# Routed expert blocks: transposed first layers with copied weights, biases on ACT and DVE, 71 blocks

**Trace summary.** The page is one execution under the profiler, slowest core; times in us unless marked ns, Lnnn a source line. Parts: engine busy times, 40 slices in busy tenths (PEclk is TensorE's granted clock), DMA queues, the critical chain, the costliest instruction groups (busy, mean ns, idle before and its releaser), DMA issues. The chain is left out here.

```text
span 2579.9 us, 47888 instructions
## 1 busy us (share of the span) xinstructions
PE 2096.3 (81%) x16968; PEld 1310.4 (51%) x16969; DVE 1623.0 (63%) x2749; ACT 1009.0 (39%) x1885; POOL 453.7 (18%) x612
## 2 busy tenths in 40 slices
PE   2888888679799999996968899999999999643150
PEld 2666666368566666665857633333333333242140
DVE  4666666557443334334654599999999999286922
ACT  2545554332100000002322257777877778410010
POOL 3000000200111111102434111111111111110054
PEclk9999999889899999997989879999999999855585
DMA  2000000551211111113328888755754700210054
GB/s 82 2 0 0 0 0 0 196 221 66 79 41 41 41 41 41 41 37 126 110 73 272 230 60 71 60 46 46 64 37 41 61 2 2 70 49 16 1 162 131
DMA packets 207090, 171.36 MB, mean 66 GB/s; under 512 B 121772, under 2 KB 184920, under 8 KB 204920
## 3 DMA queue, kind: packets, MB, share of 16 engines
q1 hardware_dynamic: 186872, 126.57, 26.2%
q0 software_dynamic: 17792, 26.39, 3.8%
q10 hardware_dynamic: 2304, 16.78, 1.8%
HBM read 105.43 MB, written 63.97 MB: 66 GB/s over the span
## 5 line engine op out<-in xcount | busy, mean ns | idle before, releaser
L1760 DVE TENSOR_REDUCE ga_nmax<-banks 128x1 fp32r<-128x1024 f32 x512 | 620.7, 1220 | 47.1 <-PE banks L1836 45.5
L1791 ACT ACTIVATE ga_probT<-banks 128x512 f32<-128x512 f32 x1024 | 553.4, 598 | 180.3 <-PE banks L1849 133.8
L1836 PE MATMUL banks<-a_ks,a_qs 48*128 48x512 f32 x1024 | 378.6, 457 | 28.1 <-DVE ga_nmax L1760 22.8
L1849 PE MATMUL banks<-a_qs,a_ks 49*128 49x512 f32 x1024 | 375.6, 447 | 0.7 <-ACT ga_probT L1791 0.7
L1865 PE MATMUL banks<-ga_probT,a_v 128*32 128x256 f32 (+1 forms) x3840 | 320.4, 406 | 6.4 <-ACT ga_o L1797 6.4
L1836 PEld LDWEIGHTS banks<-a_ks,a_qs 48*128 48x128 f32 x1024 | 159.4, 193 | 238.1 <-DVE ga_nmax L1760 174.4
L1275 PE MATMUL banks<-m_w,rb_xT 128*128 x576 | 273.8, 598 | 0.0
L1748 POOL DMA_DIRECT2D a_qs<-ga_max_rows x256 | 130.8, 519 | 599.7 <-DVE ga_max_rows L1767 556.4
L1257 ACT ACTIVATE rb_silu<-banks 128x512 f32<-128x512 f32 x72 | 43.0, 597 | 435.0 <-PE banks L1275 435.0
L1088 PE MATMUL banks<-sh_xnT,sh_w 128*128 128x512 f32 x768 | 184.9, 399 | 32.0 <-DVE sh_w L874 30.9
L1088 PEld LDWEIGHTS banks<-sh_xnT,sh_w 128*128 128x128 f32 x768 | 146.4, 193 | 65.1 <-issue 34.9
(11 more groups left out here) (297 smaller groups left out, 3256.6 us busy)
## 6 DMA issues: line engine op xcount, KB each, us to landing
sh_xnT<-xnT_parts ACTq DMA_DIRECT2D x16, 1024.0 KB, 4.9
sorted_out<-rb_yb SPq DMA_DIRECT2D x72, 128.0 KB, 1.7
xnT_parts<-np_parts SPq DMA_DIRECT2D x8, 1024.0 KB, 7.7
m_w<-in_L_ffn_rw_dram SPq DMA_DIRECT2D x2, 4096.0 KB
values<-pg_v SPq DMA_DIRECT2D x16, 512.0 KB, 3.1
a_v<-values SPq DMA_DIRECT2D x16, 512.0 KB, 9.0
a_qs<-queries_rounded SPq DMA_DIRECT2D x28, 256.0 KB, 8.8
a_ks<-keys_rounded SPq DMA_DIRECT2D x28, 256.0 KB, 10.1
```

What stands on the lines that cost most here:

```text
L1760: nc.vector.tensor_reduce(nmax[b % 2][:, at:at + 1], slot[:], axis=AX.X, op=ALU.max, negate=True).then_inc(use_read, 1)
L1791: nc.scalar.activation(probT[k % SETS][2 * h + n][:], b_t[ring_place["weights", w] % RING][:], ACT.Exp, scale=SCALE).then_inc(exp_ready, 1)
L1836: return nc.tensor.matmul(slot[:, HALF * kh:HALF * (kh + 1)], qs[a][rows, n, P * q:P * (q + 1)], ks[a][rows, n, HALF * kh:HALF * (kh + 1)] ...
L1849: nc.tensor.matmul(bank[:], ks[a][rows, 2 * gp + n, P * kt:P * (kt + 1)], qs[a][rows, 2 * gp + n, HALF * hf:HALF * (hf + 1)], start=True, ...
```

**Starting point.**

| what | value |
|---|---|
| time, median of 3 | 2563.13 us (2553.75 to 2564.44) |
| the profiled execution | 2581.78 us, its span 2579.9 us |
| PE busy | 2096.3 us (81%) |
| PE weight loads busy | 1310.4 us (51%) |
| DVE / ACT / GpSimd busy | 1623.0 / 1009.0 / 453.7 us |
| 850 to 1150 us: PE, its loads, DVE, ACT, GpSimd busy | 300.0, 191.7, 118.8, 27.7, 42.5 us |
| granted clock of TensorE there | 1.00 of full speed |

**Computes.**

```python
def _swiglu_stacked(x, w1, b1, w2, b2, w3, b3):      # n: expert, t: token, D = 256, H = 512
    p1 = jnp.einsum('btd,ndh->nbth', x, w1) + b1[:, None, None, :]
    p2 = jnp.einsum('btd,ndh->nbth', x, w2) + b2[:, None, None, :]
    glu = jax.nn.silu(p1) * p2
    return jnp.einsum('nbth,nhd->nbtd', glu, w3) + b3[:, None, None, :]
...
weights, indices = jax.lax.top_k(scores, 2)
routed_all = _swiglu_stacked(x, rw1, rb1, rw2, rb2, rw3, rb3)
routed = sum over the two of weights * routed_all[indices]
shared = _swiglu_stacked(x, sw1, sb1, sw2, sb2, sw3, sb3).mean(axis=0)
return shared + routed
```

**Modification.** The first two layers now have the weights as the held operand and the transposed rows as the streamed one, so that the hidden units come out transposed, and the third layer takes them as they are. For that, ACT copies the block's first weights (128 x 1024 f32) to a fixed tile and DVE the second ones. The biases of the first layers are columns, which ACT's SiLU and DVE's fused operation add; that of the third is added by DVE in its copy out of PSUM. DVE and ACT read the block's expert into a register. The transposes of the product, the one-hot tiles and the bias products are gone. PE's order becomes first layer of block j, transposes of the rows of j+1, third layer of j-1, second layer of j. There are 71 blocks in place of 72.

```diff
...
+        own_w1, own_w2 = sb("own_w1", [P, KD, H]), sb("own_w2", [P, KD, H])
+        own_b = [sb(f"own_b{s}", [P, 2, KH]) for s in range(2)]
...
+            for k, b in enumerate((ins["L0_ffn_rb1"], ins["L0_ffn_rb2"])):
+                sp.dma_start(b_rows[E * KH * k:E * KH * (k + 1)], b.rearrange("e (m p) -> (e m) p", p=P)).then_inc(b_in, 16)
+            sp.dma_start(w3[:], ins["L0_ffn_rw3"].rearrange("e (k p) d -> p e k d", p=P)).then_inc(w_in, 16)
+            sp.dma_start(b3[:], ins["L0_ffn_rb3"].rearrange("(o e) d -> o e d", o=1).broadcast_to([P, E, D])).then_inc(b3_in, 16)
...
         @block.vector
         def _(dve):
-            link = Chain(dve, step)
-            dve.wait_ge(rest_set, ONE + 1)
-            link(nc.vector.tensor_scalar(rest[:], rest[:], float(E), -1.0, ALU.is_ge, ALU.mult))
-
-            link(nc.vector.tensor_scalar(row_e[:], row_at[:], float(E), float(-E), ALU.is_ge, ALU.mult))
-            link(nc.vector.tensor_tensor(row_e[:], row_e[:], row_at[:], ALU.add))
-            dve.wait_ge(b_in, ONE + 16 * 6)
-            link(nc.vector.tensor_copy(b_hi[:], b_all[:]))
-            dve.wait_ge(b_zero, ONE + 1)
-            link(nc.vector.scalar_tensor_tensor(b_parts[0:2 * E], b_hi[:].bitcast(F32), rest[:, 0:1], b_all[:], ALU.mult, ALU.add))
+            def expert(j):
+                return dve.value_load(block_e[0:1, bass.ds(j, 1)], min_val=0, max_val=E - 1)
+
+            def own(s, j, n):
+                if not isinstance(j, int) or j >= 2:
+                    dve.wait_ge(glu_ready, ONE + j - 1)
+                nc.vector.tensor_copy(own_b[s][:], b_cols[:, :, bass.ds(n, 1), :].rearrange("p w o m -> p w (o m)")).then_inc(own_ready, 1)
+
+            def weights_of(j, n):
+                dve.wait_ge(p2_done, ONE + j)
+                nc.vector.tensor_copy(own_w2[:], w2[:, bass.ds(n, 1)].rearrange("p o k h -> p (o k) h")).then_inc(w2_ready, 1)
             def rows_in(s, j):
-
                 dve.wait_ge(xT_done, ONE + j + 1)
-                dve.wait_ge(p2_done, ONE + j - 1)
                 nc.vector.tensor_copy(xT[s][:], b_x[:, 0:D].rearrange("p (k q) -> p k q", k=KD)).then_inc(xT_ready, 1)
-                nc.vector.tensor_scalar(own[s][:], row_e[:], block_f[:, bass.ds(j, 1)], None, ALU.is_equal).then_inc(own_ready, 1)
-
-            def gated(j):
+
+            def out_rows(s, j, n, used):
+                dve.wait_ge(y_done, ONE + j + 1)
+                dve.wait_ge(kept[s], ONE + 16 * used)
+                nc.vector.tensor_tensor(yb[s][:], b_y[:, 0:D], b3[:, bass.ds(n, 1), :].rearrange("p o d -> p (o d)"),
+                                        ALU.add).then_inc(y_ready, 1)
+
+            def gated(s, j):
+                dve.wait_ge(own_ready, ONE + j + 1)
                 dve.wait_ge(silu_ready, ONE + j + 1)
                 dve.wait_ge(p2_done, ONE + j + 1)
-                dve.wait_ge(gluT_done, ONE + j)
-                nc.vector.tensor_tensor(glu[:], b_p2[:], silu[:], ALU.mult).then_inc(glu_ready, 1)
-
-            def gated_T(j):
-                dve.wait_ge(gluT_done, ONE + j + 1)
-                dve.wait_ge(y_done, ONE + j)
-                nc.vector.tensor_scalar(own_out[:], row_e[:], block_f[:, bass.ds(j, 1)], None, ALU.is_equal)
-                nc.vector.tensor_copy(gluT[:], b_g[:].rearrange("p (m q) -> p m q", m=KH)).then_inc(gluT_ready, 1)
-
-            def out_rows(s, j, used):
-                dve.wait_ge(y_done, ONE + j + 1)
-                dve.wait_ge(kept[s], ONE + 16 * used)
-                nc.vector.tensor_copy(yb[s][:], b_y[:, 0:D]).then_inc(y_ready, 1)
-
+                for m in range(KH):
+                    last = nc.vector.scalar_tensor_tensor(gluT[:, m, :], b_p2[:, P * m:P * (m + 1)], own_b[s][:, 1, m:m + 1],
+                                                          silu[:, m, :], ALU.add, ALU.mult)
+                last.then_inc(glu_ready, 1)
+
+            n = expert(0)
+            weights_of(0, n)
+            dve.wait_ge(b_done, ONE + 1)
+            nc.vector.tensor_copy(b_cols[:], b_b[:, 0:2 * E * KH].rearrange("p (w e m) -> p w e m", w=2, e=E)).then_inc(b_ready, 1)
+            dve.wait_ge(b_ready, ONE + 1)
+            own(0, 0, n)
             rows_in(0, 0)
             rows_in(1, 1)
-            gated(0)
-            with dve.Fori(0, NB // 2 - 1) as i:
-                for s in range(2):
-                    j = 2 * i + s + 1
-                    gated_T(j - 1)
-                    rows_in(s, j + 1)
-                    gated(j)
-                    out_rows(s, j - 1, i)
-            gated_T(NB - 2)
-            gated(NB - 1)
-            out_rows(0, NB - 2, NB // 2 - 1)
-            gated_T(NB - 1)
-            out_rows(1, NB - 1, NB // 2 - 1)
+            n = expert(1)
+            own(1, 1, n)
+            gated(0, 0)
+            weights_of(1, n)
+            dve.wait_ge(b3_in, ONE + 16)
+
+            def step(s, j, used):
+                before = expert(j - 1)
+                rows_in(1 - s, j + 1)
+                after = expert(j + 1)
+                own(1 - s, j + 1, after)
+                out_rows(1 - s, j - 1, before, used)
+                gated(s, j)
+                weights_of(j + 1, after)
+
+            with dve.Fori(0, PAIRS - 1) as i:
+                for h in range(2):
+                    step(1 - h, 2 * i + h + 1, i)
+            step(1, NB - 2, PAIRS - 1)
+            out_rows(1, NB - 2, expert(NB - 2), PAIRS - 1)
+            gated(0, NB - 1)
+            out_rows(0, NB - 1, expert(NB - 1), PAIRS)
         @block.scalar
         def _(act):
-            with act.Fori(0, NB) as j:
+            def expert(j):
+                return act.value_load(block_e[0:1, bass.ds(j, 1)], min_val=0, max_val=E - 1)
+
+            def weights_of(j):
+                n = expert(j)
+                act.wait_ge(p1_done, ONE + j)
+                nc.scalar.activation(own_w1[:], w1[:, bass.ds(n, 1)].rearrange("p o k h -> p (o k) h"), ACT.Copy).then_inc(w1_ready, 1)
+
+            def silus(s, j):
+                act.wait_ge(own_ready, ONE + j + 1)
                 act.wait_ge(p1_done, ONE + j + 1)
                 act.wait_ge(glu_ready, ONE + j)
-                nc.scalar.activation(silu[:], b_p1[:], ACT.Silu).then_inc(silu_ready, 1)
+                for m in range(KH):
+                    last = nc.scalar.activation(silu[:, m, :], b_p1[:, P * m:P * (m + 1)], ACT.Silu, bias=own_b[s][:, 0, m:m + 1])
+                last.then_inc(silu_ready, 1)
+
+            weights_of(0)
+            with act.Fori(0, PAIRS) as i:
+                for s in range(2):
+                    silus(s, 2 * i + s)
+                    weights_of(2 * i + s + 1)
+            silus(0, NB - 1)
         @block.tensor
         def _(pe):
@@ -1268,62 +1295,56 @@
                     last = nc.tensor.transpose(b_x[:, P * k:P * (k + 1)], xb[s][:, P * k:P * (k + 1)], g.ident[:])
                 last.then_inc(xT_done, 1)
-            def hidden(s, n, w, at, bank, done):
-                flat = w[:].rearrange("p e k h -> p (e k) h")
-                nc.tensor.matmul(bank[:], own[s][:], b_parts[:, H * at:H * (at + 1)], start=True, stop=False)
-                for k in range(KD):
-                    last = nc.tensor.matmul(bank[:], xT[s][:, k, :], flat[:, bass.ds(n * KD + k, 1), :].rearrange("p o h -> p (o h)"),
-                                            start=False, stop=(k == KD - 1))
+            def hidden(s, w, bank, done):
+                for m in range(KH):
+                    for k in range(KD):
+                        last = nc.tensor.matmul(bank[:, P * m:P * (m + 1)],
+                                                w[:, k, P * m:P * (m + 1)], xT[s][:, k, :],
+                                                start=(k == 0), stop=(k == KD - 1))
                 last.then_inc(done, 1)
-            def first(s, j, n):
-                pe.wait_ge(own_ready, ONE + j + 1)
+            def first(s, j):
+                pe.wait_ge(xT_ready, ONE + j + 1)
+                pe.wait_ge(w1_ready, ONE + j + 1)
                 pe.wait_ge(silu_ready, ONE + j)
-                hidden(s, n, w1, 0, b_p1, p1_done)
-
-            def second(s, j, n):
+                hidden(s, own_w1, b_p1, p1_done)
+
+            def second(s, j):
+                pe.wait_ge(w2_ready, ONE + j + 1)
                 pe.wait_ge(glu_ready, ONE + j)
-                hidden(s, n, w2, 1, b_p2, p2_done)
-
-            def gated_T(j):
-                pe.wait_ge(glu_ready, ONE + j + 1)
-                pe.wait_ge(gluT_ready, ONE + j)
-                for m in range(KH):
-                    last = nc.tensor.transpose(b_g[:, P * m:P * (m + 1)], glu[:, P * m:P * (m + 1)], g.ident[:])
-                last.then_inc(gluT_done, 1)
+                hidden(s, own_w2, b_p2, p2_done)
             def down(j):
                 n = expert(j)
-                pe.wait_ge(gluT_ready, ONE + j + 1)
+                pe.wait_ge(glu_ready, ONE + j + 1)
                 pe.wait_ge(y_ready, ONE + j)
```

(96 more changed lines are left out.)

**After the run.**

| | before | after |
|---|---|---|
| time, median of 4 | 2558.44 us (2545.54 to 2564.44) | 2480.78 us (2471.38 to 2492.16) |
| the profiled execution | 2581.78 us | 2485.43 us |
| its span | 2579.9 us | 2483.5 us |
| one block, start to start | 6.39 us | 5.52 us |
| the stage of the routed blocks on PE | 471.7 us | 402.8 us |

What follows compares the result with a forecast made beforehand. PE was taken to bound the routed blocks: 6.40 us per block, less 0.91 removed, plus 0.15 for short records, gives 5.64 us; 71 blocks take 400 us against 461, about 61 us less, so 2502 us, range 2482 to 2534.

Steps and rivals of the forecast that it cites:

- The bias products at their columns, 0.55 us: Per routed block on PE: two bias products of 0.22 us and an output bias of about half that leave PE.
- The four transposes at 0.36 us: Per routed block on PE: the product's four transposes, read as 0.36 us together from 1002.84 to 1003.20, leave PE.
- The records of 128 columns at 0.114 us, 0.15 us more for a block: First two layers on PE: 32 records at the shared expert's load spacing take 3.65 us, against 3.5 for columns alone.
- the prediction's way to a slower kernel: First two layers: loads don't hide, each record takes 0.19 us; block 8.0 us, kernel 2670 us; chance of slower 0.08.
- DVE with 3.8 us of work per block, and its 1.4 us for the gated units just in time: Routed blocks: DVE does about 3.8 us; gated units need 1.4 us plus wait latency within 1.9 us after the second layer.
- 71 blocks times the block: Routed stage: 71 blocks of 5.64 us make 400 us, against 461 us for 72 before; about 61 us go.

**Why the prediction was right, and where its sum was off.**

**The cause.** PE sets the time of the routed blocks, and the change takes work from PE. Before, a block took 6.39 us on PE, which was busy for 200.0 of 200 us at full granted clock; after, 5.52 us, with PE busy just as fully. By 71 blocks in place of 72 that is 72 x 6.39 - 71 x 5.52 = 68 us, and the stage got 68.9 us shorter on PE. The whole kernel went from 2558.44 to 2480.78 us; its ratio of 0.9705 (0.9644 to 0.9766) is 60 to 91 us, which holds the 69. The runs give no cause for the few microseconds above it, and they lie within that interval.

**What the saving is made of.** With the three bias products of a block left out of the old kernel, a block took 5.82 us: they cost 0.57 us. With three of its four transposes left out it took 6.07 us: the three cost 0.32, and the four 0.43 if all cost the same. With the changed kernel's first layers put back to streamed weights (8 records of 512 columns), everything else changed, a block took 5.38 us, so the turn to held weights costs 0.14 us. 6.39 - 0.57 - 0.43 + 0.14 = 5.53, against 5.52 measured. The new order of the work on PE gives nothing by itself: the kernel with streamed weights has that order, and its 5.38 us are what the old order would leave, 6.39 - 0.57 - 0.43 = 5.39. In 71 blocks that is 71 us less for what was taken from PE, 10 us given back for the short records, and one block of 6.39 us less; no run takes that block back alone, but the sum of 67 us leaves only 2 of the stage's 69 open.

**The prediction's steps.** It said that PE sets the time, that bias products and transposes leave it, that the loads hide and the other engines keep up, and it forecast 2502 us, 61 us less than 2563.13, between 2482 and 2534. The changed kernel's median is 2480.78 us, 1 us under that range; the kernel before stood at 2558.44 beside it, and the ratio on 2563.13 gives 2488. So the mechanism held, and the saving was taken too small: a block of 5.64 us was forecast, 5.52 measured. Of the 21 us between 2502 and 2480.78, 5 are the kernel before, whose median went from 2563.13 to 2558.44 with a fourth execution, and 8 are the blocks; for the other 8 the runs give no cause.

- *The bias products at their columns, 0.55 us:* right, 0.57 measured.
- *The four transposes at 0.36 us:* mis-sized, 0.43 measured. It took 0.36 us from the start of the transposes to the start of the next product in the trace. Starts of records of different kinds aren't offset alike: the same distance is 0.44 us when the product that follows is an ordinary one of the first layers. Removing three of the transposes measures one at 0.107 us. These 0.07 us a block are the largest miss of the sum, 5 us in 71 blocks; with the products it took 0.91 us for what costs 1.00.
- *The records of 128 columns at 0.114 us, 0.15 us more for a block:* right in the difference, which measures 0.14 us, with both of its sides a little high. The records are 0.112 us apart, 3.58 us for 32 in place of 3.65, and the same columns in 8 long records take 3.43 us in place of 3.5, so the two errors cancel. The 0.114 us was read from loads of the shared expert, with products of 256 columns of another type but of about the same length; that it would carry over was assumed, and it did. The Trainium skill, "TensorE: Matmul & The Clock Gate", section "Part 3: Packing small matmuls — row/col tiling", says in its list of what overlaps that weight loads overlap products in flight only when they go to different groups of rows, and ahead of it that a load to a background buffer for weights is pulled ahead of products in flight as well. This case's trace disagrees with the first: here every load fills all 128 rows, lasts 0.19 us, and yet they follow each other every 0.112 us with products of 0.107 us of columns between them. The second would allow that, but no run here shows which buffer a load goes to. Had each record taken the load's full 0.19 us, which was the prediction's way to a slower kernel, a block would have taken 8.0 us.
- *DVE with 3.8 us of work per block, and its 1.4 us for the gated units just in time:* too high. DVE was busy for 104.93 of 200 us, 2.9 us a block. The four fused operations took 1.12 us and the copy 0.68 us, not 1.22, so the margin was wider than feared: the gated units were ready at 1003.51 us, and the third layer's first load, which reads them, started at 1003.99. With both copies of weights left out a block still took 5.52 us.
- *71 blocks times the block:* right in kind. Two small terms, 0.09 us for the removed work and 0.01 for the records, and about 0.02 of rounding make the 0.12 us between 5.64 and 5.52; in 71 blocks that is 8 us, and the prediction's 61 us becomes 69. The start and the end of the stage took nothing away: PE idles there for 6.0 us before (0.77, 4.26 and 0.98) and 6.7 after (0.52, 4.74 and 1.41).

**Reading starts and ends of PE.** The distance from one start to the next made the transposes too cheap, and it makes the bias products too dear. In the kernel before, these are the rows around them (start, duration in us, engine, line, operation, tiles, shape, records):

```profile
1000.71 0.58 PE L1273 MATMUL banks<-rb_b_parts,rb_own 128*128 128x512 f32 x1
1001.12 1.88 PE L1275 MATMUL banks<-m_w,rb_xT 128*128 x4
...
1003.20 0.48 PE L1273 MATMUL banks<-rb_b_parts,rb_own 128*128 128x512 f32 x1
1003.51 1.88 PE L1275 MATMUL banks<-m_w,rb_xT 128*128 x4
...
1005.36 0.36 PE L1300 MATMUL banks<-rb_b_parts,rb_own_out 128*128 128x256 f32 x1
1005.57 1.89 PE L1302 MATMUL banks<-rb_w,rb_gluT 128*128 x8
```

Added up they give 0.41 + 0.31 + 0.21 = 0.93 us, but the old kernel without those products took only 0.57 us less for a block. The Trainium skill, "Perfetto Trace Analysis", section "Tensor Engine Instruction (MATMUL, LD_WEIGHTS)", says that a reported start is that of the prefetch of data and a reported end is estimated from the size of the instruction. No run here shows where in a product its start is taken, but this case's trace shows that neighbouring starts are no price: distances over a whole block repeat to 0.01 us (6.40 and 6.39 in the kernel before), while the three above add up to 0.36 us too much.

**What to carry to other kernels.**

Where PE is busy all through a stage, count a change of it by what leaves and joins PE, per block and over a whole period of the loop. Here the order of the work and the load of the other engines did not come in, as none of them was late. Turning a product so that its result is laid out for the next one is worth its transposes even though each 512-column record becomes four of 128: here 0.43 us of transposes went for 0.14 us of shorter records, and biases that other engines can add in passes they make anyway gave 0.57 us more. Those passes grew, from 0.60 to 1.14 us on ACT and from 0.68 to 1.12 us on DVE, on engines that had the time. Price a short group on PE by leaving it out, or by its columns, and not by the distance from its start to the next one's.

**What the runs showed of the hardware.**

- A load of 128x128 f32 weights lasts 0.19 us, but loads follow each other every 0.112 us when the products between them stream 128 f32 columns. The columns alone are 0.107 us (a quarter of the 0.43 us between records of 512), and a block with 32 records of 128 takes 5.52 us where one with 8 of 512 takes 5.38: by that difference a short record costs 0.004 us over its columns.
- DVE copies 1024 f32 elements per partition from SBUF to SBUF in 0.68 us, the time that it took for 512 from PSUM (0.684 us) in the kernel before. ACT took 1.07 us for the same 1024.
- A copy of 8 elements per partition on DVE took 0.32 us, with 0.43 us without work before it, behind the read of a register.
